# Second attention layer: split before normalising, low halves and context transposed by DMA, inverse sums applied after the product

### Which function is being tuned?

```python
x = x + tanh(g_xattn[0]) * L0_xattn(ctx, ctx, layernorm(x), mask, ...)
x = x + tanh(g_ffn[0])   * L0_ffn(layernorm(x), ...)
x = x + tanh(g_xattn[1]) * L1_xattn(layernorm(x), ctx, ...)
x = x + tanh(g_ffn[1])   * L1_ffn(layernorm(x), ...)

def L1_xattn(X, encoder_out, Wq, bq, Wkv, bkv, Wo, bo):   # b=16, lq=56, lk=1500, e=128, h=16, d=64
    Q = (X @ Wq.T + bq).reshape(b, lq, h, d)
    KV = (encoder_out @ Wkv.T + bkv).reshape(b, lk, h, 2 * d)
    K, V = KV[..., :d], KV[..., d:]
    scores = einsum('bqhd,bkhd->bhqk', Q, K) / sqrt(d)
    weights = softmax(scores, axis=-1)
    attn = einsum('bhqk,bkhd->bqhd', weights, V).reshape(b, lq, h * d)
    return attn @ Wo.T + bo
```

### What was edited?

- Probabilities stay unnormalised. The exponent's bias is raised by 14 ln 2 (before, the normalised value was multiplied by 2^14).
- One maximum over three banks instead of three and a combining one; the scores use two sets of three banks in turn (0 to 2, 3 to 5).
- GpSimd casts the exponentials to the high f16 half in SBUF, VectorE writes the low half there as a difference; both ahead of the transposes.
- TensorE transposes the high half in f16 through bank 6, and ScalarE copies it out. The low half is transposed by a DMA in SyncE's queue (128 x 1536 f16 for each tile).
- The inverse row sums are spread over the partitions by one f32 product for each tile, and VectorE multiplies the product with the context by them.
- The split context (128 x 3072 f16) is transposed by a DMA too, except that of the first batch; the raw context is loaded two batches ahead.
- The order of TensorE's work in a tile is changed: the high half of tile t-1 is transposed at tile t, and the first group's product begins at tile 5 and ends in the next batch.
- Some semaphores share a name, with shifted counts.

```diff
-        c_split1 = carve([128, KC, 2, E], F16)
-        c_keep1 = [carve([128, KC, 2, E], F16)[0:KP],
+        c_split1 = carve([128, 2, KC, E], F16)
+        c_keep1 = [carve([128, 2, KC, E], F16)[0:KP],
                    g_w[:].rearrange("p e i -> p (e i)")[0:KP, 0:KC * E].bitcast(F16)
-                   .rearrange("p (c n e) -> p c n e", c=KC, n=2)]
+                   .rearrange("p (n c e) -> p n c e", c=KC, n=2)]
         c_t1 = [carve([128, 2, KC, 128], F16) for _ in range(2)]
         GROUPS1 = [(0, 4), (4, T1)]
         before_p1 = at[0]
-        p_high1 = [carve([KP, KC, 128 * (b - a)], F16) for a, b in GROUPS1]
-        p_low1 = [carve([KP, KC, 128 * (b - a)], F16) for a, b in GROUPS1]
+        p1 = [carve([128, 2, KC, 128 * (b - a)], F16) for a, b in GROUPS1]
         u1 = carve([128, 2, ROWS])
...
+        tern_words = words // 2
+        halves1 = [t.bitcast(F16).rearrange("p (n c k) -> p n c k", n=2, c=KC)
+                   for t in (u_flat[:, tern_words:tern_words + KC * 128], wg_sb[:].rearrange("p n j h -> p (n j h)"))]
...
         U_BANK = 7
+        T_BANK = 6
+
+        def score_banks1(par, t):
+
+            first = 3 * ((t + par) % 2)
+            return bank[:, first:first + 3, 0:4 * KP]
...
+        def turned1(b, par, t):
+
+            return sem(f"turned1_{(t + par) % 2}"), 56 * (b - par) + 16 * ((T1 * par + t) // 2 + 1)
+
+        def sync_turn1(sp, b, par, t):
+
+            grp = 0 if t < GROUPS1[1][0] else 1
+            first = GROUPS1[grp][0]
+            if t == first:
+                wait_apart(sp, "sp", (sem("pv_done1"), 4 * (b - 1) + 2 * grp + 2))
+            wait_apart(sp, "sp", (sem("low_done1"), b * T1 + t + 1))
+            sp.dma_start_transpose(p1[grp][:, 1, :, 128 * (t - first):128 * (t - first + 1)],
+                                   halves1[(t + par) % 2][:, 1].rearrange("p c k -> p (c k)"))\
+                .then_inc(turned1(b, par, t)[0], 16)
+
+        def sync_turn_context1(sp, b, par):
+
+            wait_apart(sp, "sp", (sem("split_done1"), b + 1))
+            wait_apart(sp, "sp", (sem("scores1"), (b - 1) * T1))
+            sp.dma_start_transpose(c_t1[par].rearrange("p n c k -> p (n c) k"), c_split1.rearrange("p n c e -> p (n c e)"))\
+                .then_inc(sem("c_turned1"), 16)
...
+                if not (isinstance(b, int) and b + 2 >= B):
+                    sync_load_context(sp, 1, b + 2, par)
+                for t in range(T1):
+                    sync_turn1(sp, b, par, t)
+                    if t == 2 and not last:
+                        sync_turn_context1(sp, b + 1, 1 - par)
+                    if t == GROUPS1[1][0] and not last:
+                        sync_keep(sp, b + 1, 1 - par)
...
+        def pool_high1(pool, b, par, t):
+
+            wait_apart(pool, "pool", (sem("exp_done1"), b * T1 + t + 1), (sem("turned_high1"), 2 * (b * T1 + t - 1)))
+            pool.tensor_copy(halves1[(t + par) % 2][:, 0, :, 0:KP], e_row[(t + par) % 2][:].rearrange("p (c k) -> p c k", c=KC))\
+                .then_inc(sem("high_done1"), 1)
...
-                    src = c_split1[:, c, n, :]
-                    last = pe.transpose(pair_flat(no, F16)[:, 128 * c:128 * (c + 1)], src, ident16[:])
-                last.then_inc(sem(f"ct_turned{layer}"), 1)
+                    last = pe.transpose(pair_flat(n, F16)[:, 128 * c:128 * (c + 1)], c_split1[:, n, c, :], ident16[:])
+                last.then_inc(sem("ct_turned1"), 1)
 
         def projected1():
 
-            return bank[:, U_BANK, 0:2 * S]
+            return bank[:, T_BANK, 0:2 * S]
+
+        def turned_half1():
+
+            return bank[:, T_BANK, :].bitcast(F16)[:, 0:UC * 128]
+
+        def pe_turn1(pe, b, par, t, u, after_proj=False):
+
+            if u == 0:
+                pe.wait_ge(sem("high_done1"), b * T1 + t + 1)
+            wait(pe, sem("high_copied1"), 2 * (b * T1 + t) + u)
+            if after_proj:
+                pe.wait_ge(sem("block_done1"), b)
+            if isinstance(b, int) and b == B - 1 and t in (3, 4) and u == 0:
+                pe.wait_ge(sem("residual"), 2 * TT + (4 if t == 3 else EARLY))
+            for c in range(UC):
+                last = pe.transpose(turned_half1()[:, 128 * c:128 * (c + 1)], halves1[(t + par) % 2][:, 0, UC * u + c, :],
+                                    ident16[:])
+            last.then_inc(sem("turned_high1"), 1)
 
         def pe_proj1(pe, b):
 
-            pe.wait_ge(sem("u_done1"), b * 2)
+            pe.wait_ge(sem("u_scaled1"), b * 2)
             for h in range(H):
                 last = pe.matmul(projected1().rearrange("p (b s) -> p b s", b=2),
                                  out1_w[:, h, :], u1[:, :, S * h:S * (h + 1)], start=(h == 0), stop=(h == H - 1))
             last.then_inc(sem("projected1"), 2)
 
+        def pe_inverse1(pe, b, par, grp):
+
+            a, z = GROUPS1[grp]
+            pe.wait_ge(sem("u_done1"), b * 2 + grp + 1)
+            pe.wait_ge(sem("inv_done1"), b * T1 + z)
+            for t in range(a, z):
+                last = pe.matmul(bank[:, U_BANK, 128 * (t - a):128 * (t - a + 1)],
+                                 row_inv[:, par, t:t + 1].broadcast_to((128, 128)), ident[:], start=True, stop=True)
+            last.then_inc(sem("inverse1"), 1)
+
         def pe_scores1(pe, b, par, t):
             if t == 0:
-                for n in range(2):
-                    pe.wait_ge(sem(f"ct_done1_{n}"), b + 1)
-            wait(pe, sem("exp_done1"), b * T1 + t)
+                if isinstance(b, int) and b == 0:
+                    pe.wait_ge(sem("ct_done1"), 2)
+                else:
+                    pe.wait_ge(sem("c_turned1"), b * 16)
+            wait(pe, sem("exp_done1"), b * T1 + t - 1)
             for k in range(3):
                 for ql, cl in ((0, 0), (0, 1), (1, 0)):
-                    last = pe.matmul(bank[:, k, 0:4 * KP], q1[:, ql, b, 128 * t:128 * (t + 1)],
+                    last = pe.matmul(score_banks1(par, t)[:, k, :], q1[:, ql, b, 128 * t:128 * (t + 1)],
                                      c_t1[par][:, cl, 4 * k:4 * k + 4, 0:KP],
                                      start=(ql == 0 and cl == 0), stop=(ql == 1))
-                last.then_inc(sem("scores1"), 1)
+            last.then_inc(sem("scores1"), 1)
 
         def pe_pv1(pe, b, par, grp, first, end):
 
             a, z = GROUPS1[grp]
             cols = 128 * (z - a)
             if first == 0:
-                pe.wait_ge(sem("low_done1"), b * (2 * T1) + 2 * z)
-                wait(pe, sem("u_done1"), b * 2 + grp)
-                if grp == 0 and par == 0:
-                    wait(pe, sem("block_done1"), b)
-            if first == 0 and grp == 0:
-                pe.wait_ge(sem("kept1"), (b + 1) * 16)
+                for t in (z - 2, z - 1):
+                    pe.wait_ge(*turned1(b, par, t))
+                pe.wait_ge(sem("high_copied1"), 2 * (b * T1 + z))
+                wait(pe, sem("u_scaled1"), 2 * b + grp)
+                if grp == 0:
+                    pe.wait_ge(sem("kept1"), (b + 1) * 16)
             for c in range(first, end):
-                for cl, p in ((0, p_high1), (0, p_low1), (1, p_high1)):
-                    last = pe.matmul(bank[:, U_BANK, 0:cols], c_keep1[par][:, c, cl, :], p[grp][:, c, :],
-                                     start=(c == 0 and cl == 0 and p is p_high1),
-                                     stop=(c == KC - 1 and cl == 1))
-            if end == KC:
-                last.then_inc(sem("pv_done1"), 1)
+                for cl, pl in ((0, 0), (0, 1), (1, 0)):
+                    last = pe.matmul(bank[:, U_BANK, 0:cols], c_keep1[par][:, cl, c, :], p1[grp][0:KP, pl, c, :],
+                                     start=(c == 0 and cl + pl == 0), stop=(c == KC - 1 and cl == 1))
+                if c in (UC - 1, KC - 1):
+                    last.then_inc(sem("pv_done1"), 1)
...
-                    pe_turn(pe, 1, b, par, t, (0,))
-                    if t == 0:
-                        pe_turn(pe, 1, b, par, t, (1,))
-                    if t < 3 and not first:
-                        pe_pv1(pe, b - 1, 1 - par, 1, 4 * t, 4 * t + 4)
-                    if t >= 4:
-                        pe_pv1(pe, b, par, 0, 4 * (t - 4), 4 * (t - 3))
-                    if t > 0:
-                        pe_turn(pe, 1, b, par, t, (1,))
-                    if t == PROJ_AT and par == 0 and not first:
+                    turn = (b, par, t - 1) if t > 0 else (b - 1, 1 - par, T1 - 1)
+                    has_turn = not (first and t == 0)
+                    proj = t == T1 - 1 and par == 0 and not first
+                    if t >= 5:
+                        product = (b, par, 0, 3 * (t - 5), 3 * (t - 4))
+                    elif t < 2:
+                        product = (b - 1, 1 - par, 0, 3 * (t + 2), 3 * (t + 3))
+                    else:
+                        product = (b - 1, 1 - par, 1, 4 * (t - 2), 4 * (t - 1))
+                    has_product = t >= 5 or not first
```

(169 more changed lines are left out.)

111 lines of the change are left out of this document (52 added, 59 removed).

### Where does the old version spend its time?

How to read it: one execution, slowest core, us unless ns; L and a number is a source line. 1 busy time by engine, 2 the same in 40 slices (tenths; PEclk the granted TensorE clock), 3 DMA queues, 4 the chain that set the end, 5 groups by cost and what they waited for, 6 DMA issues and landing times.

```text
span 1365.9 us, 27816 instructions
## 1 busy us (share of the span) xinstructions
PE 1222.0 (89%) x10406; PEld 762.5 (56%) x10408; DVE 1024.3 (75%) x1663; ACT 769.0 (56%) x1013; POOL 395.2 (29%) x248
## 2 busy tenths in 40 slices
PE   0869899999999998788799999999999999999974
PEld 0335566566566566334456666666566666666642
DVE  6656666666666646877788888888888888888877
ACT  0525455555555555455666666666666666666642
POOL 6347666666676414331000000000000000000000
PEclk9979999999999996999999999999999999999996
DMA  5223344344244410010001110011110011110000
GB/s 153 75 78 81 85 108 114 80 113 114 78 109 114 103 60 1 0 46 1 14 32 46 46 46 24 21 45 45 45 45 21 26 43 45 45 45 23 1 0 14
DMA packets 29718, 74.66 MB, mean 55 GB/s; under 512 B 6385, under 2 KB 14961, under 8 KB 29665
## 3 DMA queue, kind: packets, MB, share of 16 engines
q1 hardware_dynamic: 23408, 70.78, 17.9%
q10 hardware_dynamic: 6256, 3.16, 0.9%
HBM read 42.30 MB, written 0.46 MB: 31 GB/s over the span
## 4 chain that ended last, share of the span: by engine, by line
PE 69%; DVE 13%; issue 8%; ACT 6%; ACTq 3%; DVEq 0%; POOL 0%
PE bank L827 13%; PE bank L809 13%; PE bank L769 8%; PE bank L685 7%; PE bank L709 5%; PE bank L713 5%; PE bank L726 4%; DVE bank_max L1498 3%; ACTq L417 2%; DVE region L1642 2%; DVE e_row L1459 2%; PE bank L850 2%; ACT region L1142 2%; PE bank L798 2%; PE bank L1054 2%
## 5 line engine op out<-in xcount | busy, mean ns | idle before, releaser
L1459 DVE CUSTOM_DVE_ANT_0 e_row<-bank,region 112x1500 f32<-112x1500 f32 x128 | 220.1, 1719 | 127.3 <-PE bank L685 126.0
L1177 ACT CAST region<-bank 125x768 f16<-125x768 f32 x224 | 178.7, 798 | 207.7 <-PE bank L769 207.7
L1142 ACT ACTIVATE region<-bank 125x896 f32<-125x896 f32 x192 | 176.0, 917 | 204.8 <-PE bank L713 204.8
L809 PE MATMUL bank<-region 128*128 128x500 f16 x1008 | 234.9, 379 | 14.6 <-ACT e_row L1168 13.1
L1517 DVE TENSOR_TENSOR region<-bank,region 125x768 f16<-125x768 f32 x224 | 209.6, 954 | 26.8 <-ACT region L1177 26.8
L1498 DVE TENSOR_REDUCE bank_max<-bank 128x1 f32<-128x500 f32 x336 | 208.9, 671 | 10.7 <-PE bank L809 10.7
L515 POOL TENSOR_TENSOR region<-c_in,region 125x1536 f16<-125x1536 f32 x16 | 49.6, 3102 | 563.3 <-ACT region L1192 563.3
L769 PEld LDWEIGHTS bank<-ident,e_row 128*125 128x125 f32 x1344 | 176.9, 189 | 31.3 <-DVE region L1517 5.5
L769 PE MATMUL bank<-ident,e_row 128*125 128x128 f32 x1344 | 180.8, 275 | 3.2 <-DVE region L1517 2.6
L1168 ACT ACTIVATE e_row<-bank,neg_max 128x1500 f32<-128x1500 f32 x112 | 169.7, 1515 | 20.2 <-DVE neg_max L1502 19.9
L809 PEld LDWEIGHTS bank<-region 128*128 (+1 forms) x1008 | 93.3, 98 | 115.4 <-issue 11.3
(11 more groups left out here) (213 smaller groups left out, 1473.2 us busy)
## 6 DMA issues: line engine op xcount, KB each, us to landing
c_in<-in_ctx SPq DMA_DIRECT2D x32, 750.0 KB
region<-region SPq DMA_DIRECT2D x64, 192.0 KB, 2.8
region<-in_mask_Bx1xSxS_if SPq DMA_DIRECT2D x32, 328.1 KB
region<-region SPq DMA_DIRECT2D x64, 96.0 KB, 2.6
region<-region SPq DMA_DIRECT2D x8, 750.0 KB
g_w<-region SPq DMA_DIRECT2D x8, 750.0 KB
g_w<-in_L_ffn_rt_gate ACTq DMA_DIRECT2D x1, 1024.0 KB, 10.0
u_w<-in_L_ffn_rt_up ACTq DMA_DIRECT2D x1, 1024.0 KB, 17.3
```

The lines of the kernel that those rows point to most:

```text
L809: last = pe.matmul(bank[:, k, 0:4 * KP], q1[:, ql, b, 128 * t:128 * (t + 1)], c_t1[par][:, cl, 4 * k:4 * k + 4, 0:KP], start=(ql == 0 and ...
L1142: act.activation(p0[:, 2 * i:2 * i + 2, :], ring0("s", h, i)[0:KP, :, 0:HALF_ROWS], ACT.Exp, scale=SCALE0)\
L1177: act.copy(p_high1[grp][:, UC * u:UC * (u + 1), 128 * at:128 * (at + 1)], pair_chunks(unit_no(1, par, ("turn", t, u)), 128)).then_inc(sem( ...
L1459: dve.tensor_tensor_reduce(out=masked.rearrange("p (a k) -> p a k", a=3), in0=bank[0:R0, 0:3, 0:4 * KP], in1=mask_bias[par][:].rearrange(" ...
```

### How long did it take before?

| | |
|---|---|
| median of 3 runs | 1364.36 us (1363.73 to 1365.16) |
| profiled execution, its time | 1367.69 us |
| profiled execution, span | 1365.9 us |
| TensorE (PE) busy | 1222.0 us (89%) |
| VectorE (DVE) busy | 1024.3 us (75%) |
| ScalarE (ACT) busy | 769.0 us (56%) |
| GpSimd (POOL) busy | 395.2 us (29%) |
| the changed loop (L1 attention, 7 x 16 tiles) | about 664 to 1322 us of the span |
| normalising pass, VectorE L1510, 112 times | 112.2 us, 1002 ns each |
| bank maxima, VectorE L1498, 336 times | 208.9 us, 671 ns each |
| low halves, VectorE L1517, 224 times | 209.6 us, 954 ns each |
| high halves, ScalarE L1177, 224 times | 178.7 us, 798 ns each |
| exponentials, ScalarE L1168, 112 times | 169.7 us, 1515 ns each |

### What was predicted before the run?

TensorE was taken to bound the second layer: 5.1 us per batch less on its path, 82 over 16 batches, with 8 back for new waits, so 1364 - 82 + 8 = 1290 us, range 1270 to 1350.

### What happened to the run time?

Change in run time: -3.3%.

| | before | after |
|---|---|---|
| median | 1364.41 us (4 runs, 1363.73 to 1365.16) | 1319.92 us (4 runs, 1318.48 to 1321.05) |
| ratio | | 0.9673, 95% interval 0.9656 to 0.969 |
| profiled execution, time and span | 1367.69, 1365.9 us | 1319.73, 1318.0 us |
| first to last exponential of the loop, start to start | 664.1 to 1316.1, 652.0 us | 663.5 to 1263.1, 599.6 us |
| from the start of the last exponential to the end | 49.8 us | 54.9 us |

The kernel is 44.5 us faster, 3.3%. The loop gained 52.4 us, 3.3 a batch, and its end gave about 5 back. These two are read from the profiled executions, which lie 48.0 us apart; the one before was 3.3 us above its median.

What follows compares the result with a forecast made beforehand.

Steps and rivals of the forecast that it cites:

- TensorE sets the pace: Second layer: TensorE, busy 626.5 us of 654, sets the pace; VectorE has 550.6 and ScalarE 422.0.
- Twelve f16 transposes at 0.67 us instead of 1.32: TensorE's probability transposes become f16: twelve cost 0.67 us instead of 1.32, 4.6 us less per batch.
- The context's transposes leave TensorE: The 24 f16 context transposes move from TensorE to the DMA: 1.34 us less per batch.
- VectorE at 4.0 us a tile and GpSimd's cast at 1.5: VectorE without the normalising pass takes some 4.0 us per tile against TensorE's 4.9; GpSimd's cast of about 1.5 fits.
- Spreading the inverse sums: Seven small f32 products a batch on TensorE, at 3.56/32 = 0.11 us each: 0.8 us more per batch.
- TensorE's new waits: One transpose bank and the longer route to the transposes make TensorE wait about 0.5 us more a batch: 8 back.
- Transposing DMAs one after another in SyncE's queue: Rival: 5.6 us a tile, 11.2 the context, 50 us a batch; TensorE waits, about 1510 us; slower given 0.17.

### Why was the prediction right in its direction and 30 us too low?

The forecast was 1290 us, range 1270 to 1350, against 1319.92 measured (1364.41 before). The main cause of the gain is TensorE's transposes of the probabilities, made in f16 instead of f32 on the engine that sets the pace: with each f16 transpose issued twice, and all else as changed, the kernel took 1363.61 us, 43.7 more. (That this is just the time of before is chance: other gains and costs of the change happen to cancel in it.) The gain stayed small because the step that applies the inverse sums (the inverse step) costs about 54 us: with that step left out, and GpSimd's subtraction cut to a twelfth so that it no longer holds VectorE up, the kernel took 1263.51 us, 56.4 less, of which 2.9 belong to a collision in the first batch that the changed kernel has as well.

- TensorE sets the pace, before and after: right. Leaving VectorE's 112 us normalising pass out of the kernel before gave 4.9 us. In a plain tile step of the changed kernel (from one tile's scores to the next's, without the inverse step), 0.66 us of added transposes made the step 0.66 us longer (4.63 to 5.29).
- Twelve f16 transposes at 0.67 us instead of 1.32: right. The chain of waits of the kernel after has six in 0.33 to 0.42 us (0.51 once, behind a wait).
- The context's transposes leave TensorE, 1.34 us a batch: right; none is left in the loop. No run put them back alone, so their 21 us are the sum of their durations.
- VectorE at 4.0 us a tile and GpSimd's cast at 1.5, both below TensorE: right. VectorE is busy 427.75 us for 112 tiles, 3.8 a tile, and a cast takes 1.44 to 1.46.
- Spreading the inverse sums, 0.11 us a product and 0.8 a batch: mis-sized. The trace before had 32 records in 3.56 us for a projection, and the projection is 16 f32 products of two records each; 3.56/32 priced half a product. Three products take 0.77 us (911.54 to 912.31) and four 1.00 us (935.67 to 936.67), 1.77 a batch. The miss is 0.97 a batch; over the 15 batches that have the step in the loop they come to 27 us instead of 13, 14 more.
- TensorE's new waits, 0.5 us a batch by the longer route to the high half: mis-sized and put in the wrong place. The plain steps have no idle time (4.67 of 4.67, 4.63 of 4.63 us busy); of what was forecast, only 0.45 us behind the projection of every second batch appears, for ScalarE's copy, 3 us in all. The waits are in the inverse step, where bank 7 passes from TensorE to ScalarE (copy), TensorE (spreading), VectorE (multiplication) and back: the two steps are 3.62 us longer than a plain one, 1.77 of it products, so 1.85 is waiting. (The profile shows 1.39 of it as idle, 0.56 and 0.83 us; its records overlap by 0.13 to 0.17 us where one follows another and not where TensorE stops, and that makes about the rest.) Part of the wait is order: in the step at 909.29 the product was done by 909.46, and ScalarE's copy of it began at 911.10, behind an exponential and the copy of a transposed half. Over 15 batches the waiting is 28 us instead of the 8 forecast, 20 more.
- The end of the loop was not in the sum: 54.9 us from the last exponential instead of 49.8. Behind the start of the last exponential now stand six more chunks of the first group's product (ten instead of four), and both inverse steps of the last batch; the second group's product stood there before too. 5 us.
- One gain was not in the sum either. Before, TensorE waited 5.8 us for the exponential ahead of scores and 10.8 us ahead of the context's transposes, between 700 and 1250 us; both waits are gone, about 20 us when scaled to the loop's 652 us (16.6 x 652/550). The new second set of score banks and the missing transposes are what can explain it; no run took one of them back alone, and leaving the normalising pass out of the kernel before left both waits as they were. This gain covered nearly half of what the costs were too low by: that the miss is only 30 us is in part luck.
- A collision in the first batch was not in the sum: VectorE's one-element addition waits under GpSimd's subtraction (2.98 us instead of 0.16), 3 us.
- The sum with these terms: 1290 + 14 + 3 + 20 + 5 - 20 + 3 = 1315. Of the last 5 us, 3.5 are the choice of executions: the terms come from profiled ones, which lie 48.0 us apart where the medians lie 44.5 apart. Some 1.5 us are not placed.
- Transposing DMAs one after another in SyncE's queue, 5.6 us a tile and 11.2 for the context, so that they set the pace (the rival at about 1510 us): wrong. With plain moves of the same sizes the kernel took 1319.08 us. The 5.6 us had been scaled from times to landing; by the same measure a tile's DMA took 3.8 us (median) and the context's 5.9. They do not run one after another by that time either: SyncE's queue is mostly held 1.44 us for a tile and 3.9 for the context, about 15 us a batch of 38.

Why the kernel took 1289.03 us with the inverse step alone left out, and not the 1261 that its tile steps let expect: VectorE's addition of the lift, an instruction with two SBUF operands of one element a lane, then fell under GpSimd's 3.10 us subtraction, took 2.02 us instead of 0.16 and held up exponential, copy and transpose, 1.7 us a batch. With the subtraction cut to a twelfth the time was 25.5 us lower. With the addition made from one SBUF operand and a constant it was 9.3 us lower: the addition no longer waited, but the next instruction with two SBUF operands did. In the changed kernel itself the subtraction and that addition meet in the first batch alone. In the later ones the inverse step delays the maximum, by little more than is needed: here the subtraction ends at 939.19 and the addition starts at 939.22.

```profile
936.09 3.10 POOL L513 TENSOR_TENSOR region<-c_in,region 125x1536 f16<-125x1536 f32 x1
...
939.22 0.16 DVE L1529 TENSOR_TENSOR neg_shift<-neg_max,lift 128x1 f32<-128x1 f32 x1
```

### What carries over to other kernels?

Moving work off the pacing engine pays tile by tile, but look for the places where the work that replaces it passes one buffer from engine to engine: here two such handovers a batch, with their products, took back 54 us of the 73 that the shorter transposes could give (0.65 us x 7 tiles x 16 batches). Price a product by the work it does, not by records of the trace, since an f32 product can be two of them. When an experiment that removes a cost gives less than the trace says it costs, compare the same stretch step by step: the cost may have been hiding another wait.

### What did the runs show of the hardware?

- A transposing DMA between SBUF tiles of 128 x 1536 f16 occupied SyncE's queue mostly for 1.44 us (1.28 to 2.72 between 900 and 945 us) and landed after 3.8 (median); one of 128 x 3072 took 3.86 and 5.9. It moves data in small packets: the execution had 251895 instead of the 29718 of before, most under 512 B. Plain moves of the same sizes between the same places had small packets too (205702 in the execution), but a smaller DMA share (0.48 against 0.63 in the same stretch). With seven of the first kind and one of the second in 38 us, TensorE waited for DMAs 1.0 us in 550.
- VectorE instructions with two SBUF operands and GpSimd instructions on SBUF hold each other up, down to an operand of one element: 0.16 us became 2.02, ending with GpSimd's subtraction. With one SBUF operand the same addition took 0.153 to 0.156 us in all 112 tiles, also under the subtraction. VectorE's multiplication with one operand in SBUF and one in PSUM took its 0.69 us under the subtraction as well (936.87 to 937.56, within 936.09 to 939.19). The Trainium skill, in the page "SBUF — State Buffer", section "SBUF: two separate sides", says that VectorE and GpSimd share one port pair under an exclusive lock, which a VectorE instruction with two SBUF inputs takes against a GpSimd instruction that reads SBUF, and that the later one waits for the whole instruction; the traces here agree, with 927.07 us for the end of the addition and 927.06 for that of the subtraction.
